# Gated attention with another order of work at the turn from head group to head group, and first-batch splits on VectorE

### What does this kernel compute?

```python
# gated attention: 16 query heads in 4 groups that share one key/value head
qkv = concat([x @ Wq, x @ Wk, x @ Wv])
qkv = silu(sum(pad(qkv, 3)[i:i + T] * Wconv[:, i] for i in range(4)))   # causal, 4 taps
g = -exp(A_log) * softplus(x @ Wa + dt_bias)
v = v * sigmoid(x @ Wb);  k = k / (norm(k) + EPS);  q = q * 64 ** -0.5
for t in range(T):                       # per query head
    Hkk = exp(g[t]) * Hkk + outer(k[t], k[t])
    Hkv = exp(g[t]) * Hkv + outer(k[t], v[t])
    xq = q[t]
    for _ in range(2):
        xq = q[t] - 0.25 * xq @ Hkk
    o[t] = xq @ Hkv
o = rms_norm(o * sigmoid(x @ Walpha)) * norm_w;  x = x + o @ Wo
# self-attention: q, k rms-normed per head of 16; softmax(q k^T / 4) v, then a projection
# cross-attention: a causal attention over 512 tokens, plus one over 1601 context tokens
```

### What was edited?

Gated attention: TensorE projects parts 2, 3, 1, then turns the outputs of the group before, then projects part 0. VectorE finishes part 0's convolution ahead of the residual add. ScalarE does part 1's SiLU before part 0's, loads the SiLU table by a written instruction at the beginning of the next group's work, and takes the exponential of `Ed` between the two halves of `Dm`; the matmuls of `Eps` stand between the two halves too. `Xs` of chunks 2 and 3 is made in the next round, between the two pairs of `Wm`.

Self-attention: for the first batch the squares, the normed parts and the two splits are made by VectorE, within the head's list, and the second batch's preparation comes behind them. Cross-attention: the first half's queries and keys of the first batch are split by VectorE; GpSimd splits the context's keys before it fills the constant rows of the context's key buffers. Later batches stay on GpSimd.

```diff
-                def project(n, b):
-
-
+                def project(n, b, parts):
                     pe.wait_ge(s_w, n * 16 + 16)
-                    for m in (2, 3, 0, 1):
...
                     pe.wait_ge(s_Gn, n + 1)
-                    pe.wait_ge(s_x, n + PRIMED)
-                    for c in range(TT):
-                        for i in range(2):
-                            mm = pe.matmul(
-                                Eps[:, c, i, :],
-                                halves[:, c * G4 + 2 * i:c * G4 + 2 * i + 2, :].rearrange("p a f -> p (a f)"),
-                                Gn[:], start=True, stop=True)
-                    mm.then_inc(s_E, 1)
                     pe.wait_ge(s_conv, n * 3 + 3 + PRIMED)
                     pe.wait_ge(s_first, n * (KW + 1) + KW + 1)
                     for cc in range(2):
+                        if cc == 1:
+                            pe.wait_ge(s_x, n + PRIMED)
+                            for c in range(TT):
+                                for i in range(2):
+                                    mm = pe.matmul(
+                                        Eps[:, c, i, :],
+                                        halves[:, c * G4 + 2 * i:c * G4 + 2 * i + 2, :].rearrange("p a f -> p (a f)"),
+                                        Gn[:], start=True, stop=True)
+                            mm.then_inc(s_E, 1)
                         for q in range(2):
...
                                                            skip_group_check=True)
                             mm.then_inc(s_Y if r < 2 else s_O, 1)
 
-                def out(n):
-
+                def turn(n):
                     pe.wait_ge(s_on, n + 1)
                     for h in range(2):
                         for c in range(TT):
                             pe.transpose(bank[:, 4 + h, c * P:(c + 1) * P],
                                          on[:, c, 2 * h:2 * h + 2, :].rearrange("p a f -> p (a f)"),
...
                     with pe.Fori(0, HKV - 1) as j:
                         n = b * HKV + j
                         attend(n)
-                        project(n + 1, b)
+                        project(n + 1, b, (2, 3, 1))
+                        turn(n)
+                        project(n + 1, b, (0,))
                         out(n)
                     attend(b * HKV + (HKV - 1))
                     if not last:
-                        project(b * HKV + HKV, b + 1)
+                        project(b * HKV + HKV, b + 1, (2, 3, 1))
+                    turn(b * HKV + (HKV - 1))
+                    if not last:
+                        project(b * HKV + HKV, b + 1, (0,))
                     out(b * HKV + (HKV - 1))
 
...
                             dve.wait_ge(s_H, n * 3 + c + 1)
                     for r in range(3):
                         for cc in range(2):
+                            if r and cc:
+                                dve.wait_ge(s_X, n * 4 + 2 * r)
+                                dve.tensor_tensor(Xs[:, 2:4], X1[:, 2:4], Ed[:, 2:4], ALU.mult).then_inc(s_Xs, 1)
                             dve.wait_ge(s_W, n * 6 + 2 * r + cc + 1)
                             for c in range(2):
                                 dve.tensor_tensor(Wm[:, cc, :, c], pair(cc)[:, :, c], Dm[:, cc, :, c], ALU.mult)\
                                 X1[:, 2 * cc:2 * cc + 2].rearrange("p c i t -> p (c i t)"), bank[:, 4 + cc, :],
                                 -DAMP, X0[:, 2 * cc:2 * cc + 2].rearrange("p c i t -> p (c i t)"),
                                 ALU.mult, ALU.add).then_inc(s_X, 1)
-                            dve.wait_ge(s_X, n * 4 + 2 * r + cc + 1)
-                            lo = max(1, 2 * cc)
-                            dve.tensor_tensor(Xs[:, lo:2 * cc + 2], X1[:, lo:2 * cc + 2], Ed[:, lo:2 * cc + 2],
-                                              ALU.mult).then_inc(s_Xs, 1)
+                            if cc == 0:
+                                dve.wait_ge(s_X, n * 4 + 2 * r + 1)
+                                dve.tensor_tensor(Xs[:, 1], X1[:, 1], Ed[:, 1], ALU.mult).then_inc(s_Xs, 1)
                     dve.wait_ge(s_O, n * 2 + 2)
                     own.end()
 
...
                         for lag in range(2, KW):
                             convolve(n + 1, lag, 0)
                             convolve(n + 1, lag, 1)
+                        for lag in range(1, KW):
+                            convolve(n + 1, lag, 2)
                     dve.wait_ge(s_out, n + 1)
                     xb = k.x[:, bass.ds(b * TT, TT), :].rearrange("p t n -> p (t n)")
                     dve.tensor_tensor(xb, bank[:, 6:8, :].rearrange("p a n -> p (a n)"), xb,
                                       ALU.add).then_inc(s_x, 1)
-                    if following:
-                        for lag in range(1, KW):
-                            convolve(n + 1, lag, 2)
                     dve.wait_ge(s_x, n + 1 + PRIMED)
 
                 ln.stats(dve)
...
                 act.activation(G3[:], by_row, ACT.Copy).then_inc(s_Gc, 1)
                 act.activation(Gs[:], by_row, ACT.Copy).then_inc(s_Gc, 1)
 
-                def first(n):
+                def first(n, m):
                     act.wait_ge(s_t, n * 32 + 32)
-                    for m in range(2):
-                        act.wait_ge(s_proj, n * 4 + 3 + m + PRIMED)
-                        act.activation(cv[:, m, :], bank[:, m, :], ACT.Identity,
-                                       scale=tap1[:, KW - 1:KW] if m else taps[:, 0, KW - 1:KW]).then_inc(s_first, 1)
-                    later(n, 1)
+                    act.wait_ge(s_proj, n * 4 + 4 - m + PRIMED)
+                    act.activation(cv[:, m, :], bank[:, m, :], ACT.Identity,
+                                   scale=tap1[:, KW - 1:KW] if m else taps[:, 0, KW - 1:KW]).then_inc(s_first, 1)
...
                 def silus(n):
-                    for at, m in enumerate((2, 3, 0, 1)):
+                    for m in (2, 3, 1, 0):
                         if m == 0:
                             act.wait_ge(s_kvt, n * 8 + 4)
                             for c in range(TT):
                         if m == 1:
                             act.wait_ge(s_other, n + 1 + PRIMED)
                         else:
-                            act.wait_ge(s_conv, n * 3 + at + 1 + PRIMED)
+                            act.wait_ge(s_conv, n * 3 + (2, 3, 0).index(m) + 1 + PRIMED)
                         if m < 2:
                             act.activation(X0[:, :, m, :], cv[:, m, :].rearrange("p (c t) -> p c t", c=TT),
                                            ACT.Silu).then_inc(s_silu, 1)
...
                     act.wait_ge(s_ssk, n + 1)
                     own.link(act.activation(lnk[:], ssk[:], ACT.Ln, bias=k.tiny[:]))
                     act.activation(nk[:], lnk[:], ACT.Exp, scale=0.5).then_inc(s_nk, 1)
-                    act.wait_ge(s_E, n + 1)
-                    act.activation(Ed[:].rearrange("p c i t -> p (c i t)"),
-                                   bank[:, 6:8, :].rearrange("p a n -> p (a n)"), ACT.Exp).then_inc(s_Ee, 1)
                     for cc in range(2):
+                        if cc == 1:
+                            act.wait_ge(s_E, n + 1)
+                            act.activation(Ed[:].rearrange("p c i t -> p (c i t)"),
+                                           bank[:, 6:8, :].rearrange("p a n -> p (a n)"), ACT.Exp).then_inc(s_Ee, 1)
                         act.wait_ge(s_D, n * 2 + cc + 1 + PRIMED)
                         act.activation(Dm[:, cc].rearrange("p q c i t -> p (q c i t)"),
...
                     act.activation(oT[:, 1], bank[:, 5, :].rearrange("p (c t) -> p c t", c=TT), ACT.Copy)\
                        .then_inc(s_oTa, 1)
 
-                first(0)
-                later(0, 2)
-                later(0, 3)
-                silus(0)
+                def convolve(n):
+                    later(n, 2)
+                    later(n, 3)
+                    first(n, 0)
+                    silus(n)
+
+                first(0, 1)
+                later(0, 1)
+                convolve(0)
 
                 def following(n):
+                    act.preload_act_table_set(SILU)
                     act.wait_ge(s_silu, n * 4)
-                    first(n)
+                    first(n, 1)
+                    later(n, 1)
 
                 def batch(b, last):
...
         self.loaded = [sem(f"{name}_loaded{u}") for u in range(buffers)]
         self.s_const = sem(f"{name}_const")
 
-    def clear(self, pool):
+    def clear_values(self, pool):
+
+        for i in range(2):
+            pool.memset(self.V[i][:, :, :, HD:HD + 1], 1.0).then_inc(self.s_const, 1)
+            pool.wait_ge(self.s_const, i + 1)
+
+    def clear_keys(self, pool):
 
         for u in range(self.buffers):
             pool.memset(self.k[u][self.ROWS:self.FULL], 1.0).then_inc(self.s_const, 1)
-            pool.wait_ge(self.s_const, u + 1)
-        for i in range(2):
```

(187 more changed lines are left out.)

8 lines of the change are left out of this document (2 added, 6 removed).

### Where does the old version spend its time?

One profiled execution on the slowest core, in us unless ns is written; L12 is line 12 of the kernel. 1 busy time (PEld: TensorE's weight loads), 2 busy tenths in 40 slices (PEclk: granted clock), 3 DMA queues, 4 the chain that ended last, 5 costly groups with the idle time before them and its releaser, 6 DMA issues. The chain is left out here.

```text
span 3039.0 us, 40736 instructions
## 1 busy us (share of the span) xinstructions
PE 2583.7 (85%) x14766; PEld 1465.2 (48%) x14766; DVE 1788.6 (59%) x3633; ACT 1322.3 (44%) x2615; POOL 571.1 (19%) x336
## 2 busy tenths in 40 slices
PE   4789889888689489995589985999999999999687
PEld 3455555555457378884233333334434434333246
DVE  4567766676444501113476753877777777878375
ACT  1343443344133022221055761467676676677530
POOL 2210111011000322221543208033024014000000
PEclk8899999999799589997689997899999999999889
DMA  1000000000110556553132205424223322420000
GB/s 44 14 19 10 19 19 16 13 20 10 52 33 12 211 161 195 181 180 88 55 84 64 83 12 131 97 75 92 58 59 70 96 59 49 96 43 1 30 0 28
DMA packets 133155, 195.91 MB, mean 64 GB/s; under 512 B 18044, under 2 KB 111880, under 8 KB 127112
## 3 DMA queue, kind: packets, MB, share of 16 engines
q1 hardware_dynamic: 124840, 183.60, 21.4%
q0 software_dynamic: 8160, 10.26, 2.0%
HBM read 138.30 MB, written 55.53 MB: 64 GB/s over the span
## 5 line engine op out<-in xcount | busy, mean ns | idle before, releaser
L1844 DVE TENSOR_REDUCE xa_at_part<-xa_bank 128x1 f32<-128x400 f32 (+5 forms) x1280 | 638.4, 551 | 208.8 <-PE xa_bank L1773 116.2
L1936 ACT ACTIVATE xa_at_pr<-xa_bank 128x512 f32<-128x512 f32 (+4 forms) x1088 | 535.1, 562 | 218.2 <-PE xa_bank L1793 146.6
L1773 PE MATMUL xa_bank<-xa_con_k,xa_con_q 96*128 96x400 bf16 (+1 forms) x1024 | 289.5, 344 | 6.6 <-DMA xa_con_k<-con_k_parts 3.8
L1793 PE MATMUL xa_bank<-xa_con_q,xa_con_k 99*128 99x512 bf16 (+1 forms) x832 | 259.7, 384 | 15.0 <-ACT xa_at_pr L1936 14.1
L1810 PE MATMUL xa_bank<-xa_at_pr,xa_con_V 128*17 128x512 f32 (+1 forms) x1664 | 223.4, 607 | 0.1
L1773 PEld LDWEIGHTS xa_bank<-xa_con_k,xa_con_q 96*128 96x128 bf16 x1024 | 95.9, 98 | 257.0 <-issue 151.1
L1504 ACT ACTIVATE ex_hT<-ex_bank,ex_b 128x256 f32<-128x256 f32 x184 | 87.1, 473 | 294.1 <-PE ex_bank L1354 294.1
L1844 DVE TENSOR_REDUCE sa_at_part<-sa_bank 128x1 f32<-128x512 f32 x256 | 160.4, 683 | 52.8 <-PE sa_bank L1773 52.8
L1354 PE MATMUL ex_bank<-ex_xsT,ex_W 128*128 128x256 f32 x736 | 164.2, 382 | 0.9 <-DVE ex_xsT L1448 0.9
L357 POOL TENSOR_TENSOR ga_cv<-ga_cv,ga_raw 128x511 f32<-128x511 f32 (+2 forms) x48 | 55.1, 1148 | 575.7 <-ACT ga_raw L747 573.0
L1366 PE MATMUL ex_bank<-ex_W,ex_hT 128*128 128x256 f32 x736 | 162.7, 379 | 0.0
(11 more groups left out here) (423 smaller groups left out, 4715.2 us busy)
## 6 DMA issues: line engine op xcount, KB each, us to landing
ex_W<-in_ex_w SPq DMA_DIRECT2D x46, 1024.0 KB, 7.1
con_k_parts<-xa_parts SPq DMA_DIRECT2D x24, 400.2 KB
xa_con_k<-con_k_parts SPq DMA_DIRECT2D x16, 600.4 KB, 8.1
ga_w<-in_ga_w SPq DMA_DIRECT2D x16, 448.0 KB
xa_con_k<-con_k_parts SPq DMA_DIRECT2D x16, 400.2 KB, 9.7
sa_q_parts<-sa_parts SPq DMA_DIRECT2D x48, 128.0 KB
sa_sa_q<-sa_q_parts SPq DMA_DIRECT2D x16, 384.0 KB, 3.8
own_q_parts<-xa_parts SPq DMA_DIRECT2D x48, 128.0 KB
```

The costliest lines, as they stand in the source:

```text
L1773: mm = pe.matmul(dst[:, 0:N], c.kind.q[c.u][0:Heads.ROWS, h, t * P:(t + 1) * P], c.kind.k[c.u][0:Heads.ROWS, h, at:at + N], start=True, st ...
L1793: mm = pe.matmul(dst[0:kn, 0:hi - lo], c.kind.k[c.u][0:Heads.FULL, 2 * pp + a, at:at + kn], c.kind.q[c.u][0:Heads.FULL, 2 * pp + a, lo:hi] ...
L1844: top = dve.reduce_max(self.part[i % 2][:, t, h, chunk:chunk + 1], self.side_bank(self.plan.index[unit])[:, 0:N], axis=AX)
L1936: act.activation(self.pr[0:kn, pair % self.PROBS, a, 0:hi - lo], self.bank[0:kn, one % self.SCORES, 0:hi - lo], ACT.Exp, scale=self.SCALE) ...
```

### How fast was the old version?

| | before |
|---|---|
| median of the runs | 3038.45 us |
| the profiled execution: time, span | 3040.87 us, 3039.0 us |
| mean granted TensorE clock | 0.925 |
| TensorE busy | 2583.7 us (85%) |
| VectorE busy | 1788.6 us (59%) |
| ScalarE busy | 1322.3 us (44%) |
| GpSimd busy | 571.1 us (19%) |
| one turn of gated attention, from one to the next | 44.2 us |
| self-attention: first instruction to first scores' matmul | 1437.73 to 1510.21 us |
| cross-attention: first instruction to first scores' matmul | 1822.24 to 1884.13 us |

### Faster or slower?

Change in run time: -2.6%.

The changed kernel takes 2959.24 us, the median of 4 runs (2958.81 to 2963.65); the kernel before took 3039.8 us beside it (3037.21 to 3042.21). The ratio is 0.9738, with a 95% interval of 0.9722 to 0.9755: 80.6 us, or 2.6%, faster.

A forecast was written before the change was run, and what follows sets the result against it. The prediction took chains of short steps between engines, no engine's total, as the bound. Gated attention's 55 and about 1 us, self-attention's 6 and cross-attention's 10 made 72 us: 3038 - 72 = 2966 us, range 2942 to 2990.

The forecast's parts named there:

- chains of short steps: Whole kernel: short steps between engines bound it, in each of 16 gated attention turns and at self- and cross-attention's start.
- Gated attention, 56 us forecast: Gated attention's turns: 3.65 us saved a turn, 55 us over 15 turns, and about 1 us in the first.
- the squares of the keys were taken to end at the same time as before: Gated attention, turn's start: ScalarE held by squares ending at 265.18, then one 0.6 us SiLU, ending 2.5 us earlier.
- the order Dm, Ed, Dm: Gated attention, decays: chunk states start before Ed is done, their last third still waits; 0.35 us.
- Wm ahead of Xs in rounds two and three: Gated attention, rounds two and three: Wm starts at about 282.3 instead of 282.72, saving 0.4 us twice.
- Self-attention, 6 us forecast: Self-attention's start: stores go out some 20 us earlier, the second batch's preparation becomes the limit, scores start about 6 us earlier.
- Cross-attention, 10 us forecast: Cross-attention's start: with the split ahead of GpSimd's 16.50 us filling, the context keys' store goes out 10 us earlier.
- The strongest way to slower: Gated attention: Xs stalls TensorE 0.69 us twice a turn, table load adds 1.28 us; 43 us, 3081 us; chance slower 0.02.

### Why was the prediction right?

**The main cause.** The kernel is 80.6 us faster because a turn of gated attention takes 39.92 us instead of 44.20, and of the 4.28 us it lost, 3.77 lie in the chain from one turn's outputs to the next turn's first round. The one part that matters most there is that VectorE finishes the queries' convolution before it adds the residual. With that alone put back the last SiLU of a turn starts 2.36 us later, TensorE's idle time ahead of the decays grows to 2.91 us, its granted clock falls to 0.50, and a turn takes 44.36 us: 14 turns of it then take 620.8 us, where the kernel before took 621.5, with all other parts of the change in place. The whole kernel then took 3018.6 us, in single executions 2997.18 to 3030.5 us, so that between 38 and 71 of the 80.6 us were gone.

**That chains of short steps bound it, and no engine's total.** Right: VectorE is busy 15.5 us longer than before, TensorE only 18.1 us shorter, and the kernel is 80.6 us faster.

**Gated attention, 56 us forecast, 67.7 us measured.** The mechanism was right, and the step was mis-sized in three places. First, the squares of the keys were taken to end at the same time as before, so that the last SiLU, right behind them, would end 2.5 us earlier. (The sum itself has a slip there: squares that end at 265.18 and a SiLU of 0.6 us give 265.8 and not 265.4, so 2.1 us.) The SiLU ends 3.25 us earlier, 13.66 us after a turn's first product of outputs instead of 16.91, because the squares end 1.06 us earlier too (13.14 us instead of 14.20): the key transposes follow the output matmuls directly, where they used to wait for the SiLUs behind a table load, and the output matmuls start 0.31 us earlier because the turned outputs are copied while part 0 is projected. The key norms so end 3.25 us earlier as well. With all four parts projected before the turn, a turn took 40.29 us, so that the order of TensorE alone is 0.37 us of it; the written table load and the order of the SiLUs were not undone by themselves, and their shares stay open. Second, the order Dm, Ed, Dm, with which the chunk states start on the first half of Dm, was put at 0.35 us; undone alone it cost 0.54 us a turn. Third, Wm ahead of Xs in rounds two and three was put at 0.8 us; with Xs made at once a turn cost 0.50 us more. Wm starts 1.07 us after its X1 begins, where it was 1.34: 0.27 us earlier, not 0.4, twice a turn. A fourth piece was not in the forecast at all: four turns of before took 44.8 to 44.9 us. In each of the four the granted clock was 0.50 while the chunk states' matmuls ran, which took 2.83 us instead of 2.00; after, the clock is 1.00 from 131 to 690 us, and no turn there is longer. That is 4 x 0.7 = 2.8 us.

Busy times and the granted clock of after, in that stretch:

```profile
131.00:690.00 559.00, 530.65 (x3418) 338.59 (x3417) 434.37 (x742) 239.94 (x491) 66.06 (x71) 1.00 0.06 18
```

**The parts need each other.** The forecast treated the convolution as a wait that goes and leaves the squares as the next limit, and this held: with the convolution alone moved in the kernel before, both SiLUs stood directly behind the squares, about half of the turns took 42.5 us instead of 44.20 and the others 42.7 to 43.7, and the kernel took 3016.27 us, 28.5 less than the kernel before beside it. What one undoes at a time (2.36 us for the convolution's delay without the clock, 0.54 for the decays, 0.50 for Xs, 0.37 for the projections) adds up to 3.77 of the 4.28 us.

**Self-attention, 6 us forecast, 6.88 measured.** The mechanism is the one that the forecast gave, as far as the trace shows; no run undid this part by itself. The stores go out 38.82 us into the stage instead of 58.00, so the keys are back early, and the second batch's preparation, now behind the splits, is what the first scores come after. The 6 us were forecast for the first scores, which come 8.9 us earlier; the maxima behind them start 7.4 us earlier, and the stage is 6.88 us shorter.

**Cross-attention, 10 us forecast, about 7 measured, 5.3 of it before the first scores.** The size was near, but the reason was for the most part another, and that is luck. The forecast had the context keys' store held up by the 16.50 us in which GpSimd fills constant rows. Timeline of before, the last of the data that GpSimd's first split needs, and its first step:

```profile
1842.18 0.69 ACT L2361 ACTIVATE xa_full<-xa_bank,xa_bcol 128x512 f32<-128x512 f32 x1 [1.03 <-PE xa_bank L2296]
...
1844.20 2.75 POOL L2380 TENSOR_TENSOR xa_parts<-xa_full,c_one 128x1536 bf16<-128x1536 f32 x1
```

The data were there at 1842.87, so filling held the split itself back by only 1.33 us. It cost more at the stage's start, where VectorE scales the four tiles of the layer norm. Timeline of before, one filling instruction and the last of the four steps:

```profile
1826.58 5.49 POOL L1583 MEMSET xa_con_k<- 3x6404 bf16 x1
1826.61 5.60 DVE L184 TENSOR_SCALAR xa_ln_xn<-c_x,xa_ln_mv,xa_ln_rstd 128x256 f32<-128x256 f32 x1
```

That step began 0.03 us behind the filling instruction and ended 0.14 us after it; a step that stands free, in the kernel after, takes 0.39 us. With the context's rows filled later, the four steps took 2.83 us instead of 7.03, and the stage's first projection started 8.58 us into it instead of 12.77. That 4.2 us was in no sum. The other gain is that GpSimd's split of the context's keys no longer stands behind its split of queries and keys, which took from 1844.20 to 1855.94 and is VectorE's now.

The forecast had no term for the two splits running at the same time. They did, and VectorE's last two steps took 4.29 and 4.65 us instead of 1.76, GpSimd's first three 3.55, 4.60 and 4.25 instead of 2.85, 3.21 and 2.85. They took turns: the steps ended at 1770.74 (GpSimd), 1772.35 (VectorE), 1775.42 (GpSimd) and 1777.04 (VectorE), each about the length of one step alone after the other engine's. With GpSimd held back until VectorE was done, every step had its own length; GpSimd's split ended 1.1 us later in the stage, but VectorE's, which the first scores wait for, 5.4 us earlier, and the first scores came 51.87 us into the stage, 10.0 us earlier than before. So taking turns cost the first scores 4.7 us. The Trainium skill's page "SBUF — State Buffer", section "Who interferes with whom", says that a VectorE instruction with two SBUF inputs contends with a GpSimd instruction that reads SBUF, and that the ports they share are an exclusive lock. The trace agrees: the two engines' steps end one after the other, 1.6 and 3.1 us apart.

How much of the 7 us lasts is open. In four other profiled executions with this same cross-attention (the kernel after with one part of gated attention undone) the first scores came as early, 56.4 to 56.9 us into the stage, but the stage as a whole was 3.65 us shorter than before, where it was 6.62 in the execution of after.

In sum, by the profiled executions, gated attention gave 11.7 us more than forecast, self-attention 0.9 more, and cross-attention with what follows 2.8 less.

**The strongest way to slower** was that Xs between the Wm pairs stalls TensorE, and that the written table load comes on top of the automatic one. Neither happened: the rounds got 0.5 us shorter, and each turn still has two table loads of 1.28 us, one of which now lies where ScalarE waited for TensorE.

### What carries over to other kernels?

In a loop whose engines hand short steps to each other, look for the step of the last arriver that stands behind work nobody waits for (here a residual add ahead of a convolution), and ask at once what becomes the next limit: moved alone this part brought 28.5 us, with the parts around it gated attention gained 67.7 us. A wait on the path can cost twice, once as itself and once by the clock that TensorE loses while it waits. When work is moved to an engine that was idle, look at what the other engine does at that time: here VectorE and GpSimd took turns, and it paid to let the one go first whose result is waited for.

### What was not expected of the hardware?

With the convolution behind the add, an idle stretch of TensorE of 2.91 us ahead of the decays was followed by a granted clock of 0.50 (the lower of the two levels, 1.2 GHz) for some 7 us (355.3 to 362.0 us); in that execution 14 of 15 turns took 44.2 to 44.4 us. A turn so lost 2.08 us on top of the 2.36 us of the delay itself: VectorE's chunk states waited 0.42 and 1.88 us for the decays, where after they waited 0 and 0.16. With the same program another execution took 2997.18 us at a mean clock of 0.929 where this one took 3028.33 at 0.912. Before the change, with idle gaps of 1.60 and 1.29 us in a turn's start, the clock fell to 0.50 in 7 of 15 turns, and only 4 of them were long: those in which it fell on the chunk states and not on the decays ahead of them. The Trainium skill's page "TensorE: Matmul & The Clock Gate", section "What's actually happening", states that the clock has these two levels and follows how busy the engine has been; the trace agrees, with 0.50 and 1.00.

Of four scaling steps on VectorE in cross-attention's start, one took 5.60 us: it began just behind a GpSimd instruction of 5.49 us that filled constant rows, and ended just after it. After the change, beside filling instructions of 1.80 and 0.50 us, the four steps took 1.41, 0.63, 0.63 and 0.39 us. Before and after, each of the seven steps that met a filling instruction ended 0.14 to 0.17 us behind that one's end, so that here the length of the single GpSimd instruction set what VectorE lost.

A load of ScalarE's function table cost 1.28 us and little more: at 291.00 it follows a SiLU that ends at 290.99, it ends at 292.28, and the logarithm behind it starts at 292.30. The Trainium skill's page "ScalarE: Activation LUTs", section "What ACT_TABLE_LOAD costs", gives 1283 ns for the load and 1380 ns for a drain with it; the first agrees, and the drain doesn't show in this trace.
